# First group statistics in a shorter chain, first tile in halves, another order on ScalarE, and 42 products on zeros at the start

### What does this kernel compute?

```python
def _gn(v, G=32, eps=1e-5):
    g = v.reshape(B_, G, C_ // G, H_, W_)
    m = jnp.mean(g, axis=(2, 3, 4), keepdims=True)
    s = jnp.var(g, axis=(2, 3, 4), keepdims=True)
    return ((g - m) / jnp.sqrt(s + eps)).reshape(v.shape)

def conv1x1(Wm):
    y = jnp.einsum('oc,bchw->bohw', Wm, x)      # x here is _gn(x)
    return y.reshape(B, h, dh, N)
q, k, v = conv1x1(Wq), conv1x1(Wk), conv1x1(Wv)
scores = jnp.einsum('bhdn,bhdm->bhnm', q, k) * scale
attn = jax.nn.softmax(scores, axis=-1)
out = jnp.einsum('bhnm,bhdm->bhdn', attn, v)
return x + jnp.einsum('oc,bchw->bohw', Wp, out)
```

### What was edited?

It has these parts, all in the first 30 us of the program:

- The third x tile is loaded in two halves of 512 columns with a semaphore each, and its statistics start on the first half.
- ScalarE takes the root straight from PSUM with eps as its bias, in place of VectorE's copy with eps added; VectorE's copy of the mean moves behind the spread; the Newton step is written so that the scale and the shift come from one intermediate (`t0`), and one link of the chain goes.
- ScalarE rounds the first tile in halves, then the second tile's high part, and only then writes the first tile's float32 copy; the third tile's high part stands ahead of the second tile's copy. VectorE in place of GpSimd makes the second tile's low part.
- TensorE starts the first projection on the first half of the tile, then orders the eight products of the first tile by what they wait for; the low products of the first set and the V products of the second tile move.
- The 7 idle products on a weight tile become 42 products on a zeroed tile: 28 ahead of the mean's small product, 4 between the mean's and the variance's, 10 behind the variance's. Their output bank is not read.

```diff
-    IDLE_PRODUCTS = 7
+    IDLE_PRODUCTS = (28, 4, 10)
...
+        zeros = p_hi[:, SPLITS - 1, 0:BANK]
...
+        def wait_x_lo(eng, kt):
+            if kt == 1:
+                eng.wait_ge(xn_lo_made, 1)
+            else:
+                eng.wait_ge(xn_lo_done[kt // KA], 1 + (kt == 2) if kt < KA else kt - KA + 1)
...
             def load_x(a):
                 for m in range(KA):
+                    if a == 0 and m == KA - 1:
+                        for h in range(HALVES):
+                            cols = slice(h * BANK, (h + 1) * BANK)
+                            sp.dma_start(x_raw[:, m, cols], x_split[a, :, m, cols]).then_inc(x_in[m] if h else x_half, 16)
+                        continue
...
+            def idle(count):
+                for n in range(count):
+                    pe.matmul(psum[:, 5, :], zeros[:, 0:P], zeros, start=True, stop=True)
+
+            pe.wait_ge(zeros_set, 1)
+            idle(IDLE_PRODUCTS[0])
             pe.wait_ge(avg_here, 16)
             group_mean(0)
+            idle(IDLE_PRODUCTS[1])
             group_variance(0)
-
-            pe.wait_ge(w_hi_done, 1)
-            for n in range(IDLE_PRODUCTS):
-                pe.matmul(psum[:, 5, :], w_parts[0][:, 0, 0:P], w_parts[0][:, 0, 0:BANK], start=True, stop=True)
+            idle(IDLE_PRODUCTS[2])
...
-            project_high(0)
-            project_high(1, {1: group_mean, 3: group_variance})
+            pe.wait_ge(xn_half, 1)
+            pe.wait_ge(w_lo_done, 1)
+            project(0, [(0, 0, 0), (0, 1, 0)], first=True)
+            pe.wait_ge(w_hi_done, 2)
+            project(1, [(0, 0, 0)], first=True)
+            pe.wait_ge(xn_hi_done[0], 1)
+            project(2, [(0, 0, 0), (0, 1, 0)], first=True)
+            project(3, [(0, 0, 0)], first=True)
+            pe.wait_ge(w_lo_done, 2)
+            for n in (1, 3):
+                project(n, [(0, 1, 0)])
+            project_high(1)
+            group_mean(1)
+            project_high(2, {2: group_variance})
             project_low(0)
-            project_high(2)
             project_low(1)
-            project_low(2)

             pe.wait_ge(norm_done, A)
-            pe.wait_ge(wv_hi_done, 1)
-            for j in range(4):
-                values_of(j, 0, (PRODUCTS[0], PRODUCTS[2]))
+            for kt in range(2):
+                pe.wait_ge(wv_hi_done, kt + 1)
+                for j in range(4):
+                    values_of(j, kt, (PRODUCTS[0], PRODUCTS[2]))
+                if kt == 0:
+                    project_low(2)
...
             def variance_root(a):
-                act.wait_ge(var_taken, a + 1)
-                act.activation(scalars[:, a, 10:11], scalars[:, a, 5:6], ACT.Sqrt).then_inc(root_done, 1)
+                act.wait_ge(var_ready, a + 1)
+                act.activation(scalars[:, a, 10:11], psum[:, 7, 0:1], ACT.Sqrt, bias=eps[:]).then_inc(root_done, 1)
...
-            for kt in range(KA):
-                normalise(kt)
+            for kt in range(2):
+                round_x(kt)
+            normalise(0)
+            round_x(2)
+            normalise(1)
             variance_root(1)
+            normalise(2)
...
-            for kt in range(KA):
+            for kt in (0, 2):
                 x_lo(kt)
...
                 dve.wait_ge(mean_ready, a + 1)
-                dve.tensor_copy(mean, psum[:, 6, 0:1])
                 link(dve.tensor_tensor(dev, mom[:, 0:1], psum[:, 6, 0:1], ALU.subtract))
                 dve.tensor_scalar(spread, dev, dev, mom[:, 1:2], ALU.mult, ALU.add).then_inc(spread_done, 1)
+                dve.tensor_copy(mean, psum[:, 6, 0:1])
+                if a == 1:
+                    x_lo(1)

                 dve.wait_ge(var_ready, a + 1)
+                dve.wait_ge(root_done, a + 1)
                 dve.tensor_scalar(minus_half, psum[:, 7, 0:1], EPS, -0.5, ALU.add, ALU.mult)
-                dve.tensor_scalar(var, psum[:, 7, 0:1], EPS, None, ALU.add).then_inc(var_taken, 1)
-                dve.wait_ge(root_done, a + 1)
-                link(dve.reciprocal(rs, bits))
-                for n in range(NEWTON):
-                    link(dve.tensor_scalar(t0, rs, rs, minus_half, ALU.mult, ALU.mult))
-                    link(dve.tensor_scalar(rs, t0, 1.5, rs, ALU.add, ALU.mult))
-                dve.tensor_scalar(shift, mean, -1.0, rs, ALU.mult, ALU.mult).then_inc(norm_done, 1)
+                link(dve.reciprocal(guess, root))
+                dve.tensor_scalar(minus_mean, mean, -1.0, guess, ALU.mult, ALU.mult)
+                link(dve.tensor_scalar(t0, guess, guess, minus_half, ALU.mult, ALU.mult))
+                dve.tensor_scalar(rs, t0, 1.5, guess, ALU.add, ALU.mult)
+                dve.tensor_scalar(shift, t0, 1.5, minus_mean, ALU.add, ALU.mult).then_inc(norm_done, 1)
...
+            dve.memset(eps[:], EPS)
+            dve.memset(f32(zeros), 0.0).then_inc(zeros_set, 1)
```

More of the change, by code:

```diff
@@ L141, in build @@
         avg = sb("avg", [P, P])
+        eps = sb("eps", [P, 1])
         stats = sb("stats", [P, A, KA * HALVES, 6])
-        scalars = sb("scalars", [P, A, 11])
+        scalars = sb("scalars", [P, A, 13])
         half_max = sb("half_max", [P, 2, QT, 2])
@@ L270, in build @@
         neg_clear = sem("neg_clear")
+        zeros_set = sem("zeros_set")
         w_hi_done = sem("w_hi_done")
@@ L279, in build @@
         var_ready = sem("var_ready")
-        var_taken = sem("var_taken")
+        x_half = sem("x_half")
+        xn_half = sem("xn_half")
         root_done = sem("root_done")
@@ L285, in build @@
         xn_lo_done = [sem(f"xn_lo_done{a}") for a in range(A)]
+        xn_lo_made = sem("xn_lo_made")
         proj_done = sem("proj_done")
@@ L595, in project_high @@
                 for n in range(4):
-                    if kt == 0 and n < 2:
-                        pe.wait_ge(w_lo_done, n + 1)
-                    project(n, [(kt, 0, 0), (kt, 1, 0)], first=(kt == 0))
+                    project(n, [(kt, 0, 0), (kt, 1, 0)])
                     if between is not None and n in between:
@@ L603, in project_low @@
             def project_low(kt):
-                pe.wait_ge(xn_lo_done[kt // KA], kt % KA + 1)
+                wait_x_lo(pe, kt)
                 for n in range(4):
                     project(n, [(kt, 0, 1)], last=(kt == KT - 1))
-            project_high(0)
-            project_high(1, {1: group_mean, 3: group_variance})
+            pe.wait_ge(xn_half, 1)
[12 more added lines that the diff above has]
+            project_high(2, {2: group_variance})
             project_low(0)
-            project_high(2)
             project_low(1)
-            project_low(2)
             pe.wait_ge(norm_done, A)
-            pe.wait_ge(wv_hi_done, 1)
-            for j in range(4):
-                values_of(j, 0, (PRODUCTS[0], PRODUCTS[2]))
+            for kt in range(2):
[4 more added lines that the diff above has]
+                    project_low(2)
             for kt in range(KA, KT):
@@ L624, in _ @@
                 for j in range(4):
-                    values_of(j, kt, PRODUCTS[1:2] if kt == 0 else PRODUCTS)
+                    values_of(j, kt, PRODUCTS[1:2] if kt < 2 else PRODUCTS)
             for j in range(4, VJ):
@@ L712, in variance_root, with round_x @@
             def variance_root(a):
-                act.wait_ge(var_taken, a + 1)
-                act.activation(scalars[:, a, 10:11], scalars[:, a, 5:6], ACT.Sqrt).then_inc(root_done, 1)
+                act.wait_ge(var_ready, a + 1)
+                act.activation(scalars[:, a, 10:11], psum[:, 7, 0:1], ACT.Sqrt, bias=eps[:]).then_inc(root_done, 1)
+            def round_x(kt):
+                scale_and_shift = dict(bias=scalars[:, 0, 9:10], scale=scalars[:, 0, 6:7])
+                act.wait_ge(norm_done, 1)
+                if kt == 0:
+                    act.activation(xn[:, 0, kt, 0:BANK], x_raw[:, kt, 0:BANK], ACT.Identity, **scale_and_shift).then_inc(xn_half, 1)
+                    act.activation(xn[:, 0, kt, BANK:N], x_raw[:, kt, BANK:N], ACT.Identity, **scale_and_shift).then_inc(xn_hi_done[0], 1)
+                else:
+                    act.activation(xn[:, 0, kt, :], x_raw[:, kt, :], ACT.Identity, **scale_and_shift).then_inc(xn_hi_done[0], 1)
             def normalise(kt):
@@ L719, in normalise @@
                 act.wait_ge(norm_done, a + 1)
-                if a == 0:
-                    act.activation(xn[:, 0, kt, :], x_raw[:, kt, :], ACT.Identity, **scale_and_shift).then_inc(xn_hi_done[a], 1)
                 if kt >= 2:
-                    act.wait_ge(xn_lo_done[(kt - 2) // KA], (kt - 2) % KA + 1)
+                    wait_x_lo(act, kt - 2)
                 act.activation(xn_tmp[kt % 2], x_raw[:, kt, :], ACT.Identity, **scale_and_shift).then_inc(xn_made, 1)
@@ L885, in _, with x_lo @@
         def _(dve):
+            def x_lo(kt):
+                dve.wait_ge(xn_made, kt + 1)
+                dve.wait_ge(xn_hi_done[0], kt + 1)
```

(7 more changed lines are left out.)

### Where does the old version spend its time?

One profiled execution on the slowest core, in us unless ns is written; L12 is line 12 of the kernel. 1 busy time (PEld: TensorE's weight loads), 2 busy tenths in 40 slices (PEclk: granted clock), 3 DMA queues, 4 the chain that ended last, 5 costly groups with the idle time before them and its releaser, 6 DMA issues.

```text
span 447.9 us, 7728 instructions; the slowest of 8 cores (446.4 to 447.9 us)
## 1 busy us (share of the span) xinstructions
PE 429.0 (96%) x1929; PEld 354.1 (79%) x1929; DVE 340.9 (76%) x441; ACT 289.5 (65%) x529; POOL 316.6 (71%) x154
## 2 busy tenths in 40 slices
PE   0899999999999999999999999999999999999997
PEld 0689999977887888878787887878877677877886
DVE  3666333178889999999999999899998999676231
ACT  1776311137987777879788698877888687787000
POOL 0648300027898779999899998999989998687600
PEclk9999999999999999999999999999999999999999
DMA  7674000012211213125422243314154216100565
GB/s 205 194 238 98 1 0 1 0 23 60 48 38 24 49 36 83 32 54 153 130 61 61 61 142 104 85 45 127 42 167 119 70 25 211 28 24 1 188 213 186
DMA packets 28984, 38.40 MB, mean 86 GB/s; under 512 B 15496, under 2 KB 15888, under 8 KB 28944
## 3 DMA queue, kind: packets, MB, share of 16 engines
q1 hardware_dynamic: 28944, 37.93, 30.1%
HBM read 23.66 MB, written 7.91 MB: 70 GB/s over the span
## 4 chain that ended last, share of the span: by engine, by line
PE 88%; DVE 4%; ACT 2%; issue 2%; DMA 2%; POOL 0%; SPq 0%; DVEq 0%; ACTq 0%; POOLq 0%
PE psum L487 22%; PE psum L559 18%; PE psum L542 17%; PE psum L504 11%; PE psum L520 9%; PE psum L573 9%; DMA v<-in_x 2%; DVE half_max L935 1%; PE psum L694 1%; ACT p L758 1%; DVE parts L970 1%; ACT p_hi L760 1%; POOL w_parts L825 0%; ACT low_half L770 0%; DVE q L927 0%
## 5 line engine op out<-in xcount | busy, mean ns | idle before, releaser
L833 POOL TENSOR_TENSOR p_lo<-p,p_hi 128x1024 fp32r<-128x1024 f32 x93 | 222.7, 2402 | 35.7 <-ACT p_hi L760 34.1
L758 ACT ACTIVATE p<-psum 128x512 f32<-128x512 f32 x192 | 115.8, 603 | 62.6 <-PE psum L542 61.7
L935 DVE TENSOR_REDUCE half_max<-psum 128x2 f32<-128x1024 f32 x96 | 116.4, 1212 | 34.9 <-PE psum L520 33.8
L970 DVE TRANSPOSE_TENSOR_REDUCE parts<-p 128x32 f32<-128x1024 f32 x96 | 118.8, 1238 | 8.2 <-ACT p L758 5.9
L760 ACT ACTIVATE p_hi<-psum 128x512 fp32r<-128x512 f32 x192 | 116.5, 607 | 0.0
L487 PE MATMUL psum<-xn,w_parts 128*128 128x512 f32 x432 | 112.1, 392 | 0.3 <-POOL w_parts L825 0.3
L542 PE MATMUL psum<-q,k 128*128 128x512 f32 x384 | 104.7, 392 | 0.3 <-ACT p_hi L760 0.3
L487 PEld LDWEIGHTS psum<-xn,w_parts 128*128 128x128 f32 x432 | 81.4, 189 | 17.9 <-issue 1.0
L542 PEld LDWEIGHTS psum<-q,k 128*128 128x128 f32 x384 | 71.1, 188 | 18.3 <-issue 4.0
L559 PE MATMUL psum<-p_hi,v_parts 128*128 128x512 f32 x192 | 63.5, 392 | 0.3 <-DVE v L988 0.2
L559 PE MATMUL psum<-p_lo,v_parts 128*128 128x512 f32 x192 | 63.2, 390 | 0.0
(11 more groups left out here) (94 smaller groups left out, 424.8 us busy)
## 6 DMA issues: line engine op xcount, KB each, us to landing
wp_parts<-v SPq DMA_DIRECT2D x6, 768.0 KB, 5.0
raw_weights<-in_wqk SPq DMA_DIRECT2D x10, 384.0 KB, 3.7
v<-in_x SPq DMA_DIRECT2D x6, 512.0 KB, 9.9
k<-k SPq DMA_DIRECT2D x24, 128.0 KB, 2.3
q<-q SPq DMA_DIRECT2D x24, 128.0 KB, 2.3
recip_all<-recip_rows SPq DMA_DIRECT2D x24, 128.0 KB, 3.0
p<-in_x SPq DMA_DIRECT2D x12, 256.0 KB, 5.0
out<-p SPq DMA_DIRECT2D x11, 256.0 KB, 4.2
```

The source lines that it names most:

```text
L758: act.activation(p32[:, s % P_SLOTS, place], psum[:, SCORES + i, :], ACT.Exp, scale=SCALE).then_inc(exp_done, 1)
L833: pool.tensor_tensor(p_lo[:, s % SPLITS, :], p32[:, s % P_SLOTS, :], f32(p_hi[:, s % SPLITS, :]), ALU.subtract).then_inc(p_lo_done, 1)
L935: dve.tensor_reduce(half_max[:, :, t, h], banks, AX.X, ALU.max, negate=True).then_inc(max_done, 1)
L970: dve.tensor_reduce(parts[:, t, :], p32[:, s % P_SLOTS, :].rearrange("p (c j) -> p c j", j=SQUARE), AX.X, ALU.add, apply_transpose=True).t ...
```

### What were the times without the change?

| | before |
|---|---|
| time, median of 3 (lowest to highest) | 449.88 us (449.65 to 451.29) |
| the profiled execution's own time | 449.47 us |
| its span in the profile, slowest core | 447.9 us |
| spans of the 8 cores | 446.4 to 447.9 us |
| PE busy | 429.0 us (96%) |
| DVE busy | 340.9 us (76%) |
| POOL busy | 316.6 us (71%) |
| ACT busy | 289.5 us (65%) |
| PE's share of the chain that ended last | 88% |

### What was predicted before the run?

From its first projection product TensorE was taken to bound the kernel (96% busy, 88% of the chain). An earlier start 2.1, faster products 1.0, less gaps 0.8 gave 2.3 us, called 2.5: 447.4 us, between 445.8 and 449.7.

### What happened to the run time?

New time over old: 1.0026, so close to no change.

| | before | after |
|---|---|---|
| time, median of 23 runs each | 449.67 us | 451.31 us |
| ratio, with its 95% interval | | 1.0026 (1.0015 to 1.0036) |
| the profiled execution's own time | 449.47 us | 451.37 us |
| its spans, lowest and highest core | 446.4, 447.9 us | 446.3, 449.8 us |

The account below looks back on a forecast made before the run.

Parts of the forecast that it names:

- A gain at the start reaches the end nearly whole: TensorE hardly waits from its first projection product (17.69 us) on, so time saved before it should shorten the whole kernel.
- The strongest way to the other side: Start: TensorE stays slow through the products on zeros, first product near 20 us, about 453 us; slower by over 0.5%: 0.07.
- The size of the start's gain: Start and first products: 2.1 + 1.0 - 0.8 = 2.3 us, put at 2.5 us with V's products filling gaps.
- Half a tile of statistics less: Behind the last x load: half of the 1.29 us statistics row goes, saving about 0.65 us.
- The variance was to be there before 13 us: Before the root: fewer statistics and small products on a running TensorE; the root then waits for ScalarE's first cast, 13.35 us.
- The shorter chain from root to rounding: Between root and rounding at the start: 1.45 us in place of 1.58, so rounding starts at 14.85 us.
- the first product: First projection: half a tile rounded in 0.62 us, there at 15.5 us; product starts at 15.6 us, 2.1 us earlier.
- Products at the higher rate: First projection products: with TensorE busy from about 2 us, five products save 0.20 us each, 1.0 us.
- New gaps: After the first product: TensorE waits for ScalarE's tiles, low parts and the second set's scale, costing about 0.8 us.

### Why was the prediction wrong?

**The main cause.** The kernel went from 449.67 to 451.31 us because the change altered the length of the engines' programs, TensorE's above all. Packets that carry TensorE's program (16 KB, about one in 256 of its instructions) then fell beside transfers that the attention steps wait for. Adding 73 idle waits to TensorE's program in the kernel before, as many instructions as the change added, and nothing else, gave 451.25 us and a ratio of 1.0035. One store shows it most plainly, the seventh of the reciprocals. It landed after 1.5 to 1.6 us on all eight cores with 4,771 instructions in TensorE's program, and after 2.3 to 2.9 us on all eight with 4,844, in the changed kernel and in the old one with 73 waits. With 4,774, or with 256 more than 4,771, it landed after 1.5 to 1.6 us again, in the changed kernel too. The path on the slowest core: that store took 1.59 us to issue in place of 0.52, SyncE's next store and load left 1.3 us later, the load took 7.2 us to land in place of 5.7, and ScalarE's cast of a weight piece waited 1.82 us for it. Behind the cast stood a copy that VectorE and then TensorE needed, and TensorE lost 1.09 us at one product and 0.6 us in the steps behind it. With the cast moved behind that copy the changed kernel took 448.08 us, with the slow issues still in its trace. Only some cores are hit in a run, but the time is that of the slowest: 35 of 160 core spans stood over 448.6 us against 4 of 152 before.

**"A gain at the start reaches the end nearly whole."** This is the step that failed: 0.85 us gained by 59 us on the mean of the cores became 1.64 us lost in the kernel's time. The step rested on TensorE's 96% busy time and its 88% of the chain. They said that the attention steps did not wait before the change, but not by how little: the cast came 6.6 us after the issue of its load, and the loads that were issued behind a store took 5.3 to 6.6 us to land. The strongest way to the other side was taken to be a slow TensorE at the start, near 453 us. It did not happen: the 28 first products took 9.21 us, not 11.2. The way that came true was not among those named.

**The size of the start's gain.** Forecast were 2.3 us; on the mean of the cores it was 0.85 us near 59 us, measured at the 1,700th product from the end (the marker), and 0.64 and 0.87 us in two other pairs of kernels that differ by the same change (with the cast later in both, and with the load ahead of the store in both). The terms, on core 1:

- Half a tile of statistics less was to save 0.65 us; it saved 0.09 us (11.65 to 11.56 us; 0.28 us on the mean of the cores). The halves of the load were worth nothing: with the third tile loaded in one piece again the start was as early and the time 451.19 us.
- The variance was to be there before 13 us, and the root to wait only for a cast that ends at 13.35 us. The cast ended at 13.57 us, the variance's product at 13.64 us, and the root started at 13.74 us.
- The shorter chain from root to rounding was to take 1.45 us in place of 1.58. It took 1.63 us, and 1.62 to 1.73 us on the eight cores against 1.58 to 1.59 us before, so this stretch got no shorter. What the chain saved lies ahead of the root, which started 0.10 us behind the variance's product in place of 0.43 us. (From 13.35 us, 1.45 us more is 14.80 us; the forecast has 14.85.)
- Half a tile took 0.81 us to round in place of 0.62, and the first product, forecast for 15.6 us, started at 16.44 us. That is 1.25 us gained of 2.1.
- Products at the higher rate were to save 1.0 us. The first twelve took 3.01 us against 3.79 us, so 0.78 us; over the eight cores they took 3.0 us against 3.3 to 3.8 us, so 0.5 us on the mean. The granted clock reads 1.00 in all these stretches.
- New gaps were put at 0.8 us. TensorE waited for the second set's statistics and for a low part; from the start of one product to the start of the next these two waits cost 0.82 and 0.42 us, 1.2 us in all. On the mean of the cores it stood idle 0.5 us more than before between the first product and the marker.

On this core 0.48 us were left at the marker; 0.3 us of the difference is spread over many products.

**What is left of the gain.** With ScalarE's cast moved behind the copies in both kernels the changed one was 0.47 us faster (448.08 against 448.55 us), and the mean core span was 0.36 us shorter. In the profiled executions of this pair the marker came 0.64 us earlier on the mean of the cores, and the rest took 0.5 us longer (0.4 to 0.8 us by core). Most of that is the pause of VectorE near 281 us, which every variant of the changed kernel has. It stands at a fixed count of VectorE's instructions, and such pauses come at distances of about 128 instructions or multiples of it in both kernels. That it comes from the length of VectorE's program is likely, and not shown by a run.

**What the runs did not settle.** Why a program packet slows an issue or a landing is read from coincidence in the traces: 27 of 29 slow issues before and 41 of 42 after (over 0.4 us more than the median of their kind) had one in flight beside them, but most issues beside a packet were not slow. The Trainium skill, "Runtime: NRT & Kernel Launch", section "Instruction fetch mechanics", says that a program is streamed in 16 KiB blocks of 256 instructions over a DMA queue of its own, at a cost that is mostly hidden. By size and rhythm the traces agree for TensorE's queue (19 packets, 0.31 MB, for 4,844 instructions); the cost was not small for SyncE's transfers beside a packet (1.59 us in place of 0.52 for one issue), and there the measurement decides. The Trainium skill, "DMA: Bandwidth & Descriptors", section "Queues, rings and completion order", says that each DMA engine takes turns between queues packet by packet. The store that landed after 2.7 us in place of 1.6 fits with that, but no run here separates it from other causes. Why the load took 7.2 us to land is open as well. A kernel with TensorE's program brought back to nearly the old length, by 7 products on zeros in place of 42, still took 450.9 and 451.6 us, with an 8 KB packet of the other program queue beside a 1.07 us issue; which engine's program that was is not shown. And the 73 waits do not account for all of the loss behind the start. They cost 1.65 us, while the changed kernel lost about 2.5 us there (1.64 us of time and the 0.85 us gained before); the pause near 281 us makes up 0.3 to 0.4 us of the rest, and some 0.5 us is not assigned.

### What carries over to other kernels?

A change of some dozens of instructions at the start can move the time in the middle of a long unrolled program: compare traces core by core, by the same product, before crediting or blaming the code that was changed, and look at the slowest core, not the median one. Where a transfer's margin is below 1 us, put the instruction that waits for it behind those that others wait for; here that edit, which also put a store and a low half later, made the kernel before 1 us faster and took most of the new loss away. To test whether a difference comes from a program's length alone, add as many idle waits where the engine has nothing to do, in a run of its own, and place them where they cost nothing: 183 waits put between products that other work waited for brought the changed kernel to 474.64 us, at a granted clock of 0.81 for some 160 us on six cores. Then follow one transfer through all the lengths.

### What did the runs show of the hardware?

- Nearly all slow DMA issues of SyncE (over 0.4 us more than the median of their kind) had a program packet of 8 or 16 KB in flight beside them (27 of 29 before, 41 of 42 after). With a 16 KB packet in flight in the first 0.3 us of an issue, about half of the issues were slow (26 of 51 and 39 of 69). All 18 or 19 packets of 16 KB together are 0.3% of the DMA time.
- The same 4 KB store was issued in 0.52 to 0.53 us and landed after 1.5 to 1.6 us on eight cores with 4,771, 4,774 or 5,027 instructions in TensorE's program. With 4,844 it landed after 2.3 to 3.0 us (five kernels), and its issue took up to 1.86 us.
- VectorE shows pauses of 0.31 to 0.37 us without a releaser at fixed counts of its instructions (186, 315 and 698 before; 441, 571 and 827 after), the same on all eight cores.
- Waits that are already satisfied followed each other by 0.106 us in TensorE's queue; seven between two products opened a gap of 0.46 to 0.51 us.
- The last 512 KB of 1.5 MB, split into two transfers, gave a start no earlier than in one (the 1,700th product from the end came at 59.12 us in halves and at 58.99 us whole).
